# Two row buffers instead of four, and loops of four tiles instead of eight, in the expert stage of a decoder kernel

## The chip, the cores and the metric

The kernel runs on one core of a Trainium2 chip. The metric is the device time of one execution in microseconds (us). The chip's engines, as the profile names them: PE (TensorE, matrix products; PEld is its weight load), DVE (VectorE), ACT (ScalarE), POOL (GpSimd) and SP (SyncE, which here only issues DMAs). A `q` behind an engine's name (ACTq, DVEq) is its instruction sequencer: register work, waits and DMA issues.

## The reference

One post-norm decoder layer in float32 on x of 32 x 128 x 256: causal self-attention with 16 heads of 16, a retention-like cross attention to a context, and a mixture-of-experts feed-forward, each added to its input and layer-normalised. Only the last of the three matters here:

```python
hs = einsum('bsd,ndf->nbsf', x, sw1) + sb1           # one shared expert, for every row
shared_out = einsum('nbsf,nfd->bsd', swiglu(hs), sw2) + sb2.sum(0)
probs = softmax(x @ gate_w + gate_b)                 # 8 experts, the best 2 of each row
cw = weights of the top 2, zero for the others
hr = einsum('bsd,edf->ebsf', x, rw1) + rb1           # 256 -> 2 x 256
out_e = einsum('ebsf,efd->ebsd', silu(a) * b, rw2) + rb2   # a, b = halves of hr
return layernorm(x + shared_out + einsum('ebsd,bse->bsd', out_e, cw))
```

## The kernel before

The attention part (up to about 440 us) gates the rows as it goes and sends each row twice, with its two experts' weights and its row number, to a DRAM table `sent` that is sorted by expert. The expert stage then walks over that table in 71 tiles of 128 rows, each tile with one expert. The constant TILES is 71.

For tile i the work is, in this order: `load` (the tile `xg`, 128 x 261, from `sent`; issued by ACT), `turn_x` (PE transposes), `out_x` (ACT copies them to `xgT`), `hidden` (PE, four matmuls of 512 columns, L1014), `biased` (DVE adds the expert's bias, L1549), `silu` (ACT, L1202), `product` (POOL multiplies the halves, L650), `turn_h` (PE), `out_h` (ACT, L1212), `result` (PE, four matmuls of 256 columns, L1023), `out_y` (DVE adds the bias, result in `yg`, L1565), `weighted` (ACT scales the row by its gate weight and writes `yw`, L1218), and `add_rows` (POOL issues an indirect DMA that adds the 128 rows of `yw` to their places in a DRAM array, L666). There are two such arrays, `totals[0]` for even and `totals[1]` for odd tiles; two adds to one array are never in flight together. DVE also copies the row numbers of each tile into a column of `result_row` for that DMA (`rows_of`, L1560), and adds up the gate weight with POOL (`weight_parts`, L1554; `tile_weight`, L654).

The engines work on different tiles at the same time, in an order written out by hand. The order in turn i is:

- PE: turn_x(i+1), turn_h(i-1), result(i-2), hidden(i+1)
- DVE: biased(i), weight_parts(i), out_y(i-2), rows_of(i)
- ACT: out_x(i+1), silu(i), out_h(i-1), weighted(i-2), load(i+3)
- POOL: product(i), wait for yw, row numbers and the add of tile i-5, tile_weight(i), add_rows(i-3)

Each engine executes its own list strictly in order. What another engine or a DMA has done is waited for through semaphores. `row_added[0]` and `row_added[1]` count the finished adds of even and odd tiles, 16 per add; the helper `after(eng, sem, count)` is a wait that is left out where the count is a constant not above zero.

PE's turns stand in a loop with four turns in its body. Those of DVE, ACT and POOL stand in loops with eight turns in the body: eight turns ahead of the loop, seven rounds, seven turns behind it. `expert(i)` and `first_row(i)` read a number from a table in SBUF into a register: the expert of a tile, and its first row in `sent`.

`yw` has four places of 128 x 256 (it reuses the memory of `rot` of the attention part), `result_row` eight columns. So weighted(i-2) waits until the add of tile i-6 has landed (L1217), and rows_of(i) until that of tile i-8 has (L1559).

Behind the last add, SP loads both arrays back (L574), DVE joins them, and the last layer norm follows; the shared expert's work for half of the rows runs beside that.

Of the kernel before, what the change touches and what calls it, by code (L numbers as in the profile page):

```python
# [8 lines left out]
U32 = mybir.dt.uint32  # L9
# [83 lines left out]
def decoder_kernel(nc, x, ctx_turned, wqkv, xwq, xwk, xwv, gate_w, gate_b, sw1, sb1, sw2, sb2,  # L93
                   rw1, rb1, rw2, rb2, table_f32, table_bf16, x_turned, x_blocks, out):
    ctx = ExitStack()
    with ctx:
        def sb(name, shape, dt=F32):
            return ctx.enter_context(nc.sbuf_tensor(name, shape, dt))
# [157 lines left out]
        weight = sb("weight", [P, 4])  # L256
        result_row = sb("result_row", [P, 8], U32)
        xgT = sb("xgT", [P, 2, DC, P])
# [5 lines left out]
        yg = sb("yg", [P, 2, D])  # L264
        yw = rot[:, :, :, :].rearrange("p r m t -> p (r m t)").rearrange("p (s d) -> p s d", d=D)

# [317 lines left out]
        def _(eng):  # L584
# [62 lines left out]
            def product(i, r):  # L647
                eng.wait_ge(sil_set, i + 1)
                after(eng, gh_turned, i - 1)
                eng.tensor_tensor(gate_h[:, r, :], hid[:, r, FFN:2 * FFN], sil[:, r, :], ALU.mult).then_inc(gh_set, 1)  # L650
# [6 lines left out]
            def wait_rows(i, r, added):  # L657


                eng.wait_ge(yw_set, i + 1)  # L660
                eng.wait_ge(packet_row, i + 1)
                after(eng, row_added[r], 16 * added)

            def add_rows(slot):

                eng.indirect_dma_start(totals[slot % 2], bass.IndirectOffsetOnAxis(ap=result_row[:, slot:slot + 1], axis=0),  # L666
                                       yw[:, slot % 4, :], None, compute_op=ALU.add).then_inc(row_added[slot % 2], 16)

# [10 lines left out]
            add_rows(0)  # L679

            def tiles(k, ns=range(8)):
                for n in ns:
                    product(8 * k + n, n % 2)
                    wait_rows(8 * k + n - 3, (n + 1) % 2, 4 * k + (n - 3) // 2)
                    tile_weight(8 * k + n, n % 4)
                    add_rows((n - 3) % 8)

            tiles(0, range(4, 8))
            with eng.Fori(1, TILES // 8) as k:
                tiles(k)  # L690
            tiles(TILES // 8, range(TILES % 8))
            for i in range(TILES - 3, TILES):
                wait_rows(i, i % 2, i // 2)
                add_rows(i % 8)

# [388 lines left out]
        def _(eng):  # L1084
# [129 lines left out]
            def weighted(i, r, slot, added):  # L1214
                eng.wait_ge(yg_set, i + 1)
                eng.wait_ge(weight_set, i + 1)
                after(eng, row_added[r], 16 * (added - 1))  # L1217
                eng.activation(yw[:, slot, :], yg[:, r, :], ACT.Copy, scale=weight[:, slot:slot + 1]).then_inc(yw_set, 1)  # L1218

            def tiles(k, many=8):  # L1220
                first, last = isinstance(k, int) and k == 0, isinstance(k, int) and k > 0
                for n in range(many):
                    i = 8 * k + n
                    if not (last and n == many - 1):
                        out_x(i + 1, (n + 1) % 2)
                    silu(i, n % 2)
                    if not (first and n == 0):
                        out_h(i - 1, (n - 1) % 2)
                    if not (first and n < 2):
                        weighted(i - 2, n % 2, (n - 2) % 4, 4 * k + (n - 2) // 2)  # L1230
                    if not (last and n + 3 >= many):
                        load(i + 3, (n + 3) % 4)
# [3 lines left out]
            tiles(0)  # L1236
            with eng.Fori(1, TILES // 8) as k:
                tiles(k)
            assert TILES % 8 == 7
            tiles(TILES // 8, TILES % 8)  # L1240
            out_h(TILES - 1, (TILES - 1) % 2)

# [27 lines left out]
        def _(eng):  # L1270
# [287 lines left out]
            def rows_of(i, slot, added):  # L1558
                after(eng, row_added[slot % 2], 16 * added)  # L1559
                eng.tensor_copy(result_row[:, slot:slot + 1], xg[:, slot % 4, D:D + 1]).then_inc(packet_row, 1)  # L1560

# [7 lines left out]

            def tiles(k, many=8):  # L1570
                first = isinstance(k, int) and k == 0
                two_before, before = None, None
                for n in range(many):
                    i = 8 * k + n
                    this = expert(i)
                    biased(i, n % 2, this)
                    weight_parts(i, n % 4, 2 * k + n // 4 + 1)
                    if n < 2 and not first:
                        two_before = expert(i - 2)
                    if two_before is not None:  # L1580
                        out_y(i - 2, n % 2, two_before)
                    rows_of(i, n, 4 * k + n // 2 - 3)
                    two_before, before = before, this
                return two_before, before

            tiles(0)
            with eng.Fori(1, TILES // 8) as k:
                tiles(k)
            two_before, before = tiles(TILES // 8, TILES % 8)
            out_y(TILES - 2, TILES % 2, two_before)  # L1590
# [94 lines left out]
```

## Time and profile before

| | |
|---|---|
| time, median of 3 runs | 765.67 us (765.64 to 767.07) |
| the profiled execution: its own time | 767.07 us |
| its span (first to last instruction) | 765.0 us |
| expert stage, first to last add | 489.2 to 705.3 us |
| busy: PE, DVE, ACT, POOL | 92%, 62%, 59%, 49% of the span |
| granted TensorE clock, mean | 0.979 of full speed |

The busy shares are over the whole span, of which the expert stage is the third quarter. A row of the timeline gives the start (us from the span's start), the duration (us), engine, line, operation, output and inputs; in square brackets how long the engine had been idle before and what ended that idle time. "issue" means that the profile shows nothing for which the engine waited.

### The profile page before, as it was taken

What the parts mean: (1) busy time and instruction counts of PE and PEld (TensorE: products, weight loads), DVE (VectorE), ACT (ScalarE), POOL (GpSimd) and SP (SyncE); (2) the same over time, 40 slices, a digit from 0 to 9 for tenths busy, and PEclk for the clock granted to TensorE, in tenths of its full rate; (3) what the DMA queues carried; (4) which work ended last, traced back from release to release, by engine and by line L of the source; (5) the groups of instructions that cost most, each with busy time, mean ns of one, the idle gap of its engine ahead of it and who ended that gap; (6) DMA issues with size and microseconds to landing.
All of it is one profiled execution on the core that took longest, in us unless ns stands there. A gap on an engine that the chain in (4) does not pass through costs nothing.

```text
span 765.0 us, 19153 instructions
## 1 busy us (share of the span) xinstructions
PE 704.2 (92%) x5464; PEld 531.8 (70%) x5465; DVE 476.4 (62%) x1435; ACT 449.7 (59%) x1242; POOL 375.1 (49%) x524
## 2 busy tenths in 40 slices
PE   6977899899999999999997897899999999999973
PEld 5866788788888888888875554556565556665542
DVE  2545588788888889888866545344444444443575
ACT  0267788788888888888862221445444444453225
POOL 1001134235445545544545471577777777777212
PEclk9998999999999999999999999999999999999987
DMA  8743564523233323323454257545555555554963
GB/s 292 259 150 105 188 220 146 196 64 93 71 86 91 76 86 100 111 78 102 123 157 160 72 195 205 131 82 86 85 83 88 84 83 83 83 88 59 300 228 138
DMA packets 84778, 97.97 MB, mean 128 GB/s; under 512 B 12160, under 2 KB 76288, under 8 KB 83680
## 3 DMA queue, kind: packets, MB, share of 16 engines
q1 hardware_dynamic: 59728, 64.03, 27.5%
q0 software_dynamic: 14752, 23.53, 15.6%
q10 hardware_dynamic: 10224, 9.49, 4.7%
q8 instruction: 39, 0.64, 0.4%
q14 instruction: 35, 0.29, 0.1%
HBM read 55.90 MB, written 41.10 MB: 127 GB/s over the span
## 4 chain that ended last, share of the span: by engine, by line
PE 66%; DMA 7%; DVE 7%; issue 7%; SPq 6%; POOL 4%; ACT 2%; ACTq 1%; POOLq 0%; DVEq 0%
PE ps L1014 12%; PE ps L1023 6%; PE ps L777 6%; PE ps L874 4%; PE ps L765 4%; PE ps L742 4%; PE ps L787 4%; PE ps L745 3%; PE ps L898 3%; PE ps L877 3%; POOL total L666 3%; PE ps L817 3%; DMA attn_only<-in_ctx 2%; PE ps L1000 2%; PE ps L797 2%
## 5 line engine op out<-in xcount | busy, mean ns | idle before, releaser
L1089 ACT ACTIVATE prob<-ps,nmax 128x128 f32<-128x128 f32 x512 | 146.9, 379 | 29.6 <-DVE nmax L1288 29.6
L1014 PE MATMUL ps<-first_use,xgT 128*128 x284 | 133.8, 593 | 1.5 <-ACT xgT L1207 1.5
L666 POOL DMA_INDIRECT total<-rot,result_row x71 | 112.1, 1579 | 14.1 <-issue 12.8
L1549 DVE TENSOR_TENSOR tile_parts<-ps,attn_only 128x512 f32<-128x512 f32 x71 | 49.1, 692 | 90.0 <-PE ps L1014 90.0
L1288 DVE TENSOR_REDUCE nmax<-ps 128x4 f32<-128x512 f32 x128 | 82.2, 685 | 23.7 <-PE ps L765 22.7
L599 POOL TENSOR_TENSOR rot<-products 128x128 f32<-128x128 f32 x128 | 61.1, 498 | 64.9 <-DVE products L1298 64.7
L1096 ACT COPY pT<-ps 128x512 f32<-128x512 f32 x128 | 76.9, 601 | 20.6 <-PE ps L777 14.4
L777 PE MATMUL ps<-tf,prob 128*128 128x128 f32 x512 | 80.0, 280 | 6.1 <-ACT pT L1096 6.1
L623 POOL DMA_INDIRECT sent<-packets,pos x64 | 63.4, 990 | 36.9 <-PE ps L765 22.6
L1014 PEld LDWEIGHTS ps<-first_use,xgT 128*128 128x128 f32 x284 | 53.5, 190 | 40.1 <-issue 36.5
L650 POOL TENSOR_TENSOR tile_parts<-tile_parts 128x256 f32<-128x256 f32 x71 | 51.1, 720 | 57.2 <-ACT tile_parts L1202 57.2
L1023 PE MATMUL ps<-first_use,ghT 128*128 x284 | 73.5, 381 | 1.2 <-DVE yg L1565 0.6
L1207 ACT COPY xgT<-ps 128x256 f32<-128x256 f32 x71 | 26.5, 373 | 76.6 <-PE ps L1000 76.6
L777 PEld LDWEIGHTS ps<-tf,prob 128*128 128x128 f32 x512 | 60.1, 143 | 12.9 <-issue 5.0
L1565 DVE TENSOR_TENSOR yg<-ps,attn_only 128x256 f32<-128x256 f32 x71 | 30.1, 425 | 48.1 <-PE ps L1023 48.1
L797 PE MATMUL ps<-prob,sw_sb 128*128 128x512 f32 x128 | 57.4, 595 | 0.9 <-DVE tile_parts L1402 0.9
L1218 ACT ACTIVATE rot<-yg,weight 128x256 f32<-128x256 f32 x71 | 36.0, 508 | 35.9 <-DVE yg L1565 35.9
L1023 PEld LDWEIGHTS ps<-first_use,ghT 128*128 128x128 f32 x284 | 48.3, 190 | 5.5 <-issue 1.8
L1000 PEld LDWEIGHTS ps<-tf,xg 128*128 128x128 f32 x142 | 17.4, 140 | 49.8 <-issue 40.1
L636 POOL TENSOR_TENSOR rstd<-mv,neg_half 128x1 f32<-128x1 f32 x32 | 17.6, 550 | 67.6 <-DVE mv L1306 67.6
L1298 DVE TENSOR_TENSOR products<-ps,tf 128x256 f32<-128x256 f32 x128 | 46.2, 404 | 5.8 <-PE ps L877 1.8
L632 POOL TENSOR_TENSOR rstd<-mv,neg_half 128x1 f32<-128x1 f32 x32 | 18.0, 562 | 56.3 <-DVE mv L1306 56.3
(140 smaller groups left out, 1443.2 us busy)
## 6 DMA issues: line engine op xcount, KB each, us to landing
xg<-sent ACTq DMA_DIRECT2D x68, 130.5 KB, 2.1
first_use<-total SPq DMA_DIRECT2D x12, 512.0 KB, 8.6
total<-zeros POOLq DMA_DIRECT2D x1, 4224.0 KB, 17.9
k_dram<-first_use SPq DMA_DIRECT2D x4, 1024.0 KB, 4.4
attn_only<-in_x_turned SPq DMA_DIRECT2D x32, 128.0 KB, 3.2
attn_only<-k_dram SPq DMA_DIRECT2D x256, 16.0 KB
attn_only<-in_x SPq DMA_DIRECT2D x32, 128.0 KB, 2.9
attn_only<-in_ctx SPq DMA_DIRECT2D x32, 128.0 KB, 2.8
```

The lines of the kernel that those rows point to most:

```text
L599: eng.tensor_tensor(rot[:, t % 2, m + e, :], ra[:, t % 2, m + e, :], rb[:, t % 2, m + 1 - e, :], ALU.add).then_inc(done, 1)
L623: eng.indirect_dma_start(sent, bass.IndirectOffsetOnAxis(ap=pos[:, t, j:j + 1], axis=0), packets[:, t % SLOTS, :], None).then_inc(sent_in[ ...
L650: eng.tensor_tensor(gate_h[:, r, :], hid[:, r, FFN:2 * FFN], sil[:, r, :], ALU.mult).then_inc(gh_set, 1)
L666: eng.indirect_dma_start(totals[slot % 2], bass.IndirectOffsetOnAxis(ap=result_row[:, slot:slot + 1], axis=0), yw[:, slot % 4, :], None, c ...
L777: mm = eng.transpose(PROBT[:, n * P:(n + 1) * P], prob[:, t % 2, 4 * u + n, :], ident)
L797: mm = eng.matmul(ps[:, bank + half, :].rearrange("p (b t) -> p b t", b=QB), sw1_sb[:, c, cols:cols + P], x2T4[:, q % EARLY, :, c, :], sta ...
L1014: mm = eng.matmul(ps[:, r, :], xgT[:, r, c, :], rw1_sb[:, bass.ds(e * (DC * 2 * FFN) + c * 2 * FFN, 2 * FFN)], start=(c == 0), stop=(c == ...
L1023: mm = eng.matmul(ps[:, 4 + r, 0:D], ghT[:, r, c, :], rw2_sb[:, bass.ds(e * (FFN // P * D) + c * D, D)], start=(c == 0), stop=(c == FFN // ...
L1089: ins = eng.activation(prob[:, t % 2, 4 * u + n, :], SCORE[u][:, n * P:(n + 1) * P], ACT.Exp, bias=nmax[:, t % 2, 4 * u + n:4 * u + n + 1])
L1096: eng.copy(pT[:, u, :, :].rearrange("p n t -> p (n t)"), PROBT).then_inc(pT_set, 1)
L1288: eng.tensor_reduce(nmax[:, t % 2, 4 * u:4 * u + 4], SCORE[u].rearrange("p (h j) -> p h j", j=P), AX_X, ALU.max, negate=True).then_inc(max ...
L1549: eng.tensor_tensor(hid[:, r, :], ps[:, r, :], rb_h[:, bass.ds(e * (2 * FFN), 2 * FFN)], ALU.add).then_inc(hid_set, 1)
```

## The change

The weighted rows `yw` get two places instead of four, now in the memory of `oT`, and `result_row` four columns instead of eight. The waits follow: weighted(i-2) now waits for the add of tile i-4, rows_of(i) for that of tile i-4. The loops of DVE, ACT and POOL get four turns in the body instead of eight: four turns ahead (POOL: the same first four, without the four that followed), 16 rounds, three turns behind. PE's and SP's lists are as they were, and each engine does the same operations in the same order.

```diff
-        result_row = sb("result_row", [P, 8], U32)
+        result_row = sb("result_row", [P, 4], U32)
...
-        yw = rot[:, :, :, :].rearrange("p r m t -> p (r m t)").rearrange("p (s d) -> p s d", d=D)
+        yw = oT[:, :, :].rearrange("p x t -> p (x t)").rearrange("p (r d) -> p r d", r=2)
...
             def add_rows(slot):
...
-                                       yw[:, slot % 4, :], None, compute_op=ALU.add).then_inc(row_added[slot % 2], 16)
+                                       yw[:, slot % 2, :], None, compute_op=ALU.add).then_inc(row_added[slot % 2], 16)
...
-            def tiles(k, ns=range(8)):
-                for n in ns:
-                    product(8 * k + n, n % 2)
-                    wait_rows(8 * k + n - 3, (n + 1) % 2, 4 * k + (n - 3) // 2)
-                    tile_weight(8 * k + n, n % 4)
-                    add_rows((n - 3) % 8)
-
-            tiles(0, range(4, 8))
-            with eng.Fori(1, TILES // 8) as k:
-                tiles(k)
-            tiles(TILES // 8, range(TILES % 8))
+            with eng.Fori(1, TILES // 4) as k:
+                for n in range(4):
+                    product(4 * k + n, n % 2)
+                    wait_rows(4 * k + n - 3, (n + 1) % 2, 2 * k + (n - 3) // 2)
+                    tile_weight(4 * k + n, n)
+                    add_rows((n + 1) % 4)
+            for i in range(TILES // 4 * 4, TILES):
+                product(i, i % 2)
+                wait_rows(i - 3, (i - 3) % 2, (i - 3) // 2)
+                tile_weight(i, i % 4)
+                add_rows((i - 3) % 4)
             for i in range(TILES - 3, TILES):
                 wait_rows(i, i % 2, i // 2)
-                add_rows(i % 8)
+                add_rows(i % 4)
...
             def weighted(i, r, slot, added):
                 eng.wait_ge(yg_set, i + 1)
                 eng.wait_ge(weight_set, i + 1)
-                after(eng, row_added[r], 16 * (added - 1))
-                eng.activation(yw[:, slot, :], yg[:, r, :], ACT.Copy, scale=weight[:, slot:slot + 1]).then_inc(yw_set, 1)
+                after(eng, row_added[r], 16 * added)
+                eng.activation(yw[:, r, :], yg[:, r, :], ACT.Copy, scale=weight[:, slot:slot + 1]).then_inc(yw_set, 1)
...
-                        weighted(i - 2, n % 2, (n - 2) % 4, 4 * k + (n - 2) // 2)
-                    if not (last and n + 3 >= many):
+                        weighted(i - 2, n % 2, (n - 2) % 4, 2 * k + (n - 2) // 2)
+                    if not last:
                         load(i + 3, (n + 3) % 4)
...
-            with eng.Fori(1, TILES // 8) as k:
+            with eng.Fori(1, TILES // 4) as k:
                 tiles(k)
-            assert TILES % 8 == 7
-            tiles(TILES // 8, TILES % 8)
+            assert TILES % 4 == 3
+            tiles(TILES // 4, TILES % 4)
...
-                eng.tensor_copy(result_row[:, slot:slot + 1], xg[:, slot % 4, D:D + 1]).then_inc(packet_row, 1)
+                eng.tensor_copy(result_row[:, slot:slot + 1], xg[:, slot, D:D + 1]).then_inc(packet_row, 1)
...
-                    i = 8 * k + n
+                    i = 4 * k + n
...
-                    rows_of(i, n, 4 * k + n // 2 - 3)
+                    rows_of(i, n, 2 * k + n // 2 - 1)
...
-            with eng.Fori(1, TILES // 8) as k:
+            with eng.Fori(1, TILES // 4) as k:
                 tiles(k)
-            two_before, before = tiles(TILES // 8, TILES % 8)
+            two_before, before = tiles(TILES // 4, TILES % 4)
```

## Rows read from the trace of the kernel before

**Rows 1.** Stretches: us; busy us of PE, PEld, DVE, ACT, POOL; granted clock; DMA.

```profile
560.00:630.00 70.00, 68.43 (x268) 41.76 (x267) 28.82 (x90) 34.47 (x90) 54.20 (x68) 1.00 0.53 85
```

**Rows 2.** The chain that ended last, turns 25 to 27: start us, us, what.

```profile
559.60 0.87 PE ps L1023 x4
...
562.62 0.86 PE ps L1023 x4
```

**Rows 3.** Timeline of turns 26 to 28, the rows on the new lap.

```profile
561.18 0.51 ACT L1218 ACTIVATE rot<-yg,weight 128x256 f32<-128x256 f32 x1 [0.47 <-DVE yg L1565]
561.58 1.58 POOL L666 DMA_INDIRECT total<-rot,result_row  x1 [0.16 <-issue]
...
562.03 0.34 ACTq L1197 DMA_DIRECT2D xg<-sent  x1
...
562.34 0.69 DVE L1549 TENSOR_TENSOR tile_parts<-ps,attn_only 128x512 f32<-128x512 f32 x1 [1.22 <-PE ps L1014]
...
562.47 0.37 ACT L1207 COPY xgT<-ps 128x256 f32<-128x256 f32 x1 [0.78 <-PE ps L1000]
...
563.06 0.42 ACT L1202 ACTIVATE tile_parts<-tile_parts 128x256 f32<-128x256 f32 x1 [0.22 <-DVE tile_parts L1549]
...
563.57 0.72 POOL L650 TENSOR_TENSOR tile_parts<-tile_parts 128x256 f32<-128x256 f32 x1 [0.41 <-ACT tile_parts L1202]
...
564.00 0.14 DVE L1560 CAST result_row<-xg 128x1 uint32<-128x1 f32 x1
564.12 0.51 ACT L1218 ACTIVATE rot<-yg,weight 128x256 f32<-128x256 f32 x1 [0.38 <-DVE yg L1565]
...
564.59 1.58 POOL L666 DMA_INDIRECT total<-rot,result_row  x1 [0.16 <-issue]
...
565.99 0.37 ACT L1207 COPY xgT<-ps 128x256 f32<-128x256 f32 x1 [1.36 <-PE ps L1000]
...
566.25 0.42 ACT L1202 ACTIVATE tile_parts<-tile_parts 128x256 f32<-128x256 f32 x1
```

**Rows 4.** The line of the row adds (L666).

```profile
L666 POOL DMA_INDIRECT total<-rot,result_row x71: 1550/1580/1631, 489.2 to 705.3; - x71
...
DMA to landing us min/median/max: 3.7/3.8/4.7
```

**Rows 5.** The chain at the end of the expert stage.

```profile
698.86 3.77 DMA total<-rot,result_row
...
702.69 0.69 issue
...
705.30 3.81 DMA total<-rot,result_row
709.13 0.36 SPq L574
```

**Rows 6.** Timeline of POOL, second add of the stage.

```profile
492.04 1.58 POOL L666 DMA_INDIRECT total<-rot,result_row  x1 [0.17 <-issue]
```

**Rows 7.** Register work of DVE at L1568, in the same columns as rows 4.

```profile
L1568 DVEq FUSED_REGOPS  x150: 53/190/206, 472.8 to 695.5; - x150
L1568 DVEq TENSOR_LOAD <-tile_expert x87: 299/309/628, 472.2 to 695.0; - x87
```

**Rows 8.** Timeline of DVE, biased of turn 9 and the pause before it.

```profile
505.92 0.69 DVE L1549 TENSOR_TENSOR tile_parts<-ps,attn_only 128x512 f32<-128x512 f32 x1 [1.13 <-PE ps L1014]
```

**Rows 9.** Timeline of ACT and POOL where their loops close (turns 23, 24).

```profile
552.55 0.34 ACTq L1197 DMA_DIRECT2D xg<-sent  x1
553.39 0.37 ACT L1207 COPY xgT<-ps 128x256 f32<-128x256 f32 x1 [1.16 <-PE ps L1000]
553.86 0.42 ACT L1202 ACTIVATE tile_parts<-tile_parts 128x256 f32<-128x256 f32 x1
...
554.44 0.72 POOL L650 TENSOR_TENSOR tile_parts<-tile_parts 128x256 f32<-128x256 f32 x1 [0.66 <-ACT tile_parts L1202]
```

**Rows 10.** Stretches, as rows 1: the ramp of the expert stage.

```profile
474.00:489.20 15.20, 12.42 (x42) 6.56 (x42) 4.37 (x14) 4.91 (x14) 3.51 (x9) 1.00 0.64 196
```

More of the change, by code:

```diff
@@ L1216, in weighted, with tiles @@
                 eng.wait_ge(weight_set, i + 1)
-                after(eng, row_added[r], 16 * (added - 1))
-                eng.activation(yw[:, slot, :], yg[:, r, :], ACT.Copy, scale=weight[:, slot:slot + 1]).then_inc(yw_set, 1)
-            def tiles(k, many=8):
+                after(eng, row_added[r], 16 * added)
+                eng.activation(yw[:, r, :], yg[:, r, :], ACT.Copy, scale=weight[:, slot:slot + 1]).then_inc(yw_set, 1)
+            def tiles(k, many=4):
                 first, last = isinstance(k, int) and k == 0, isinstance(k, int) and k > 0
                 for n in range(many):
-                    i = 8 * k + n
+                    i = 4 * k + n
                     if not (last and n == many - 1):
@@ L1568, in expert, with tiles @@
                 return eng.value_load(tile_expert[0:1, bass.ds(i, 1)], min_val=0, max_val=NE - 1)
-            def tiles(k, many=8):
+            def tiles(k, many=4):
                 first = isinstance(k, int) and k == 0
@@ L1573, in tiles @@
                 for n in range(many):
-                    i = 8 * k + n
+                    i = 4 * k + n
                     this = expert(i)
                     biased(i, n % 2, this)
-                    weight_parts(i, n % 4, 2 * k + n // 4 + 1)
+                    weight_parts(i, n, k + 1)
                     if n < 2 and not first:
```

## The prediction, made before the change was run

> **What bounds the kernel now.** I read the page's tenths first: in the expert stage, the third quarter of the span, PE is at nine tenths or more and no other engine above seven. The stretches agree [rows 1]: 68.4 of 70 us on PE, 54.2 on POOL, 34.5 on ACT, 28.8 on DVE, at the full clock of 2.4 GHz. The chain of waits says the same. It runs almost without a break over PE's L1023 and L1014, and the same step comes back 3.02 us later (559.60 to 562.62) [rows 2]. So a turn costs what PE has to do, 3.02 us, plus about 0.11 on average for the end of PE's own loop and late tiles: from 492.04 to 698.86 [rows 5, 6] are 66 turns, 206.8 us, 3.13 us each.
>
> The row adds are nowhere on that chain until the very end. There the chain shows what one costs: issued at 698.86, landed 3.77 us later, and the next add that must wait for it starts after 0.69 us more; the last one, issued at 705.30, lands 3.81 us later, and SP goes on at 709.13 [rows 5]. All 71 take 3.7 to 4.7 us from issue to landing, median 3.8 [rows 4]. That clock starts with the DMA instruction, whose own 1.58 us on POOL lie inside it. The question of this change is which engine now stands still until an add lands.
>
> **Part 1: two places for yw, four for result_row.** Take the add of tile 23, issued at 561.58 [rows 3]; it lands at 565.4. Before, only the add of tile 25, two turns on, had to wait for it. Now weighted(25), which ran at 564.12, and rows_of(27), which ran at 564.00, must wait for it too: 1.3 and 1.4 us too late. Two queues stop. Behind weighted stand, on ACT, the load of tile 30, out_x(29) and silu(28). Behind rows_of stands, on DVE, biased(28), for which silu(28) waits. POOL's product(28) waits for silu(28), and only behind product(28) may POOL issue the add of tile 25. That add is the one for which weighted(27) will wait. So there is now a closed lap from add to add, two tiles on, and it takes two turns. Its length decides, not the 1.3 us of the first delay.
>
> The lap over ACT: 3.8 landing [rows 4], 0.05 to wake (a guess near the 0.02 to 0.06 that SP and POOL took [rows 5]), 0.85 from weighted to load (561.18 to 562.03), 0.44 from load to out_x (to 562.47), 0.26 from out_x to silu (565.99 to 566.25, the pair with no other wait between them), 0.51 from silu to product (563.06 to 563.57), 1.02 from product to add (to 564.59) [rows 3]. Sum 6.93 us, 3.47 a turn.
>
> The lap over DVE: 3.8 and 0.05 again, then from rows_of to biased, then 0.72 from biased to silu (562.34 to 563.06) [rows 3], 0.51 and 1.02. The trace does not show the step from rows_of to biased unhindered: it holds the copy of 0.14, the reading of the expert's number (0.31) and the register work on it (0.19) [rows 7], so at least 0.64; and at most the 0.14 and the 1.13 of idle time before biased where PE ended that idle time, 1.27 [rows 8]. With the few short waits and address steps between them I take 0.95, nearer to the register work, since ACT's similar step from weighted to load fits into 0.85 [rows 3]. Sum 7.05 us, 3.53 a turn; the ends give 6.74 and 7.37. The two laps share the landing and the way from silu on, so the longer decides: 7.05.
>
> Since 3.53 exceeds PE's 3.02, PE is no longer late anywhere. Its own loop end, and tiles that come late from `sent`, now fall into about half a microsecond of slack each turn and cost nothing.
>
> **Part 2: loops of four turns.** Each of the three engines now closes its loop every four turns, 17 times instead of 8. Before, this was hidden behind PE. On ACT the load to out_x takes 0.84 us where the loop closes (552.55 to 553.39) against 0.44 elsewhere, so it costs 0.40; product follows silu there by 0.58 (553.86 to 554.44) against 0.51 [rows 9]. The end of the loop lies between weighted and the next out_x on ACT, between rows_of and the next biased on DVE, and between add and product on POOL (where it has idle time to hide in). I price DVE's like ACT's, 0.40. Its bounds are nothing and 0.84, the whole of ACT's pause [rows 9]. They fall into the same lap, side by side, so one lap in two over a boundary takes 7.05 + 0.40 + 0.08 = 7.53. Even and odd tiles have a lap each, but ACT, DVE and POOL do them alternately and in order, so the slower sets the pace: four turns cost 7.05 + 7.53 = 14.58 us, 3.65 a turn.
>
> The shorter code, the other memory for yw and the smaller result_row add no instruction to any turn; I price them at nothing. That fewer instructions are fetched could only save where the sequencers are late, and the rows of the stage show none but PE's.
>
> **The sum.** The first add, at 489.2 [rows 4], now holds up weighted and rows_of of turn 4 when it lands at 493.0, but the add of turn 4 itself is as before. From 492.04 on there are 66 turns: 16 times 14.58 and one lap of 7.05, 240.3 us, against 206.8: +33.5. At the end, from the add of tile 67 to that of tile 70: before 705.30 - 698.86 = 6.44 [rows 5]. Now the add of tile 68 goes out some 1.9 later (the instruction's 1.58 and a short pause), lands 3.8 later, then weighted(70) takes 0.51 with 0.05 to wake, and some 0.75 pass to the issue as in [rows 5]: 7.0, so +0.6. The final norm starts with the last landing and is as before. Together +34.1. On the profiled execution's 767.07 us (span 765.0 and 2.1 around it) that is 801.2; this execution was 1.4 above the median of 765.67, so on the median's footing it is 799.8. I say **800 us**, 4.5% slower.
>
> Its own range: at the low end, landing 3.7, the DVE step short and loop ends hidden: 6.83 a lap, 33 laps, 225.4, which is +19.2 with the 0.6 of the end and about 785. At the high end, landing 3.9, the DVE step 1.27 and 0.84 for the loop end: laps of 7.47 and 8.39, 16 x 15.86 + 7.47 = 261.2, which is +55 with the 0.6 of the end and about 821. Not all of these will be at one end, so 784 to 819.
>
> **The rivals.**
>
> The landing is in time (not slower). If the adds landed within 2.5 us of issue (564.12 - 561.58 [rows 3]), weighted would not wait; with rows_of 2.4. PE would go on setting the turn, the loop ends would hide as now, and the time would be 766, a little less if smaller loops save a late fetch. Against it: the shortest of 71 landings took 3.7 [rows 4]. The Trainium skill (DMA: Bandwidth & Descriptors, "Anatomy of one DMA — SWDGE (gpsimd) path") puts a DMA from POOL at about 2.0 us plus its bytes over 436 GB/s, for these 128 KB an estimated 2.3 us; counted from the start of the instruction that would be exactly this rival. The trace's 3.8 decides against it, unless the 2.3 us start where the instruction's 1.58 us end. It would also come out so if the new waits did not do what they say.
>
> Every delay adds up (much slower). If nothing overlapped, each turn would get the 1.3 us of the first one, 67 x 1.3 = +87: 853. For it: ACT, DVE, POOL and PE are each in order, and the wait stands in two of them. Against: no lap of dependences is that long; those that I find end at 7.1 to 7.5 for two turns.
>
> The clock (much slower). PE would be busy 3.02 of 3.65 us, 83%. If the chip then granted 1.2 GHz instead of 2.4 for the whole stage, PE's 3.02 would become up to 6.04, and 67 turns (6.04 - 3.13) x 67 = +195: 961. Against it: in the ramp PE was busy 12.42 of 15.2 us, 82%, with gaps, at the full 2.4 GHz [rows 10]. The Trainium skill (TensorE: Matmul & The Clock Gate, "A second HAM failure mode: psum-queue depth-cycling") tells of a kernel whose clock swung because PE paused shortly between groups of matmuls, which is what each turn would now have. The ramp speaks against that here.
>
> **How the numbers follow.** The forecast with its own range 0.85; beyond it in the same mechanism (a third lap longer than both, or a cheaper one) 0.05; landing in time 0.05; all delays add up 0.03; clock 0.02. Runs of one kernel differ by 0.2% (765.64 to 767.07), which is what a measurement of it can tell from no change. Landing in time splits into 0.03 within 0.2% and 0.02 faster; all the rest is slower, 0.95. The range of 784 to 819 leaves out some 0.15 to 0.2.
>
> **What would show it.** In the changed kernel: weighted waits for the DMA of `total` in nearly every turn, about 1 us or more, and so does DVE before rows_of or biased; adds are issued 3.5 us apart, with one longer distance in every four; PE idles some 0.5 us a turn; landing still 3.8; the clock stays at 1.00; the stage before 489 us and the final phase are unchanged. It is wrong if adds stay at 3.1 us (landing in time), if the distance is above 4, if only one of the two engines ever waits (then the lap over the other is the shorter), or if turns at a loop's end are no longer than others (then part 2 costs nothing and the time is about 793).

## The result and the profile after

The changed kernel takes 803.36 us (median of 4 runs, 799.6 to 815.94) against 766.12 us for the kernel before (median of 4, 765.64 to 767.07). The ratio is 1.047, 95% interval 1.042 to 1.052: 4.7% slower; 800 us and 4.5% were predicted. The run of 815.94 us was in a slower state of the chip at a lower granted clock (0.970); it is in the median of 803.36 but not in the ratio, which stands for about 802 us. The profiled execution took 801.57 us.

From the page of the kernel after: the span and the busy shares, the chain by engine, and the group of the weighted copy (busy us, mean ns, idle us before it and what ended them).

```profile
span 799.7 us, 19370 instructions
PE 710.9 (89%) x5464; PEld 527.2 (66%) x5465; DVE 480.7 (60%) x1435; ACT 449.2 (56%) x1242; POOL 374.1 (47%) x524
...
PE 45%; issue 14%; DMA 13%; POOL 9%; DVE 8%; SPq 4%; ACT 3%; DVEq 1%; ACTq 1%; POOLq 1%
...
L1217 ACT ACTIVATE oT<-yg,weight 128x256 f32<-128x256 f32 x71 | 36.1, 508 | 81.7 <-DMA total<-oT,result_row 78.9
```

The stretch of [rows 1] in the kernel after, and the 66 turns from its second to its 68th add:

```profile
560.00:630.00 70.00, 60.41 (x228) 34.82 (x228) 26.13 (x77) 29.60 (x77) 46.02 (x57) 1.00 0.45 72
489.56:732.94 243.38, 211.80 (x790) 120.13 (x790) 90.51 (x265) 101.43 (x263) 161.45 (x198) 1.00 0.45 71
```

PE falls from 68.43 to 60.41 of 70 us and no other engine takes its place: all are busy for less of the time. That is the look of a loop of waits, not of a slower engine. The waits say where it closes (kernel after, expert stage; us in total, times, longest):

```profile
ACT oT L1217 <- DMA total<-oT,result_row: 78.9, 64, 2.3
...
POOL tile_parts L650 <- ACT tile_parts L1201: 70.2, 65, 2.2
DVE result_row L1559 <- DMA total<-oT,result_row: 65.3, 59, 1.8
DVE tile_parts L1548 <- PE ps L1013: 34.3, 33, 1.4
```

Both new waits are there, in 64 and 59 of 71 turns. POOL's 70 us for silu are the same delay, passed on. The last row shows that PE has not dropped out: in 33 turns `biased` still waited for PE last (before: 67 turns, 81.5 us). The adds are as before: kernel after, all instructions of L666, then their landings (compare [rows 4]).

```profile
L666 POOL DMA_INDIRECT total<-oT,result_row x71: 1550/1580/1631, 486.4 to 739.5; - x71
...
DMA to landing us min/median/max: 3.6/3.8/4.4
```

One lap over a loop end and one without, from the chain of the kernel after (start us, us, what):

```profile
556.50 3.80 DMA total<-oT,result_row
560.33 0.05 DVE result_row L1559
...
560.71 0.32 DVEq L1567
...
561.63 0.70 DVE tile_parts L1548
...
562.43 0.42 ACT tile_parts L1201
...
563.02 0.05 POOL tile_parts L650
...
564.05 1.57 POOL total L666
...
566.90 1.58 POOL total L666
...
571.06 4.00 DMA total<-oT,result_row
```

Read the first column down: an add goes out at 556.50, DVE wakes for the row numbers at 560.33, biased, silu and product follow, and the next add of the same array goes out at 564.05, 7.55 us on. The next one follows at 571.06, 7.01 us on. [rows 2] repeated on PE every 3.02 us; in the chain from 556 to 571 us of this kernel PE does not appear. The timeline of the kernel after shows the second lap's end:

```profile
567.81 0.15 DVE L1559 CAST result_row<-xg 128x1 uint32<-128x1 f32 x1 [1.42 <-DMA total<-oT,result_row]
567.89 0.51 ACT L1217 ACTIVATE oT<-yg,weight 128x256 f32<-128x256 f32 x1 [1.84 <-DMA total<-oT,result_row]
...
568.80 0.69 DVE L1548 TENSOR_TENSOR tile_parts<-ps,attn_only 128x512 f32<-128x512 f32 x1 [0.84 <-issue]
...
569.52 0.42 ACT L1201 ACTIVATE tile_parts<-tile_parts 128x256 f32<-128x256 f32 x1
...
570.03 0.71 POOL L650 TENSOR_TENSOR tile_parts<-tile_parts 128x256 f32<-128x256 f32 x1 [1.54 <-ACT tile_parts L1201]
...
571.06 1.58 POOL L666 DMA_INDIRECT total<-oT,result_row  x1 [0.16 <-issue]
...
571.83 0.69 DVE L1548 TENSOR_TENSOR tile_parts<-ps,attn_only 128x512 f32<-128x512 f32 x1 [0.97 <-PE ps L1013]
```

The last row belongs to the other array's lap (add at 566.90, next at 574.09, 7.19 us). There PE's `hidden` ended the wait of `biased`, 1.12 us after rows_of instead of 0.99. That `hidden` had itself waited for out_x, which stood behind the late weighted. So the laps of the other array run partly over ACT and PE; whether that sets the pace is tested below.

Where the 34.7 us of span went (765.0 to 799.7), by the starts of the adds: the second add 492.04 to 489.56, -2.5; the 66 turns behind it 206.8 to 243.4, +36.6; the three last adds 6.44 to 6.56, +0.1; what follows the last add 59.7 to 60.2, +0.5.

### The profile page after: what moved, and what is told of

Its sections match the earlier page's. It is cut to its first block, busy times and chain, and to the rows that moved or that the text cites. A ratio compares the mean times of both kernels' runs of the same rounds, so it can differ in the third digit from the quotient of the medians.

```text
span 799.7 us, 19370 instructions
## 1 busy us (share of the span) xinstructions
PE 710.9 (89%) x5464; PEld 527.2 (66%) x5465; DVE 480.7 (60%) x1435; ACT 449.2 (56%) x1242; POOL 374.1 (47%) x524
## 4 chain that ended last, share of the span: by engine, by line
PE 45%; issue 14%; DMA 13%; POOL 9%; DVE 8%; SPq 4%; ACT 3%; DVEq 1%; ACTq 1%; POOLq 1%
DMA total<-oT,result_row 9%; POOL total L666 7%; PE ps L776 5%; PE ps L764 4%; PE ps L873 4%; PE ps L786 4%; PE ps L741 4%; PE ps L876 3%; PE ps L744 3%; PE ps L897 3%; PE ps L816 2%; PE ps L796 2%; PE ps L883 2%; PE ps L935 2%; DVE products L1297 2%
## 5 line engine op out<-in xcount | busy, mean ns | idle before, releaser
L1013 PE MATMUL ps<-first_use,xgT 128*128 x284 | 137.3, 606 | 26.9 <-ACT xgT L1206 26.7
L666 POOL DMA_INDIRECT total<-oT,result_row x71 | 112.1, 1579 | 14.3 <-issue 12.5
L1013 PEld LDWEIGHTS ps<-first_use,xgT 128*128 128x128 f32 x284 | 50.7, 189 | 77.3 <-issue 75.7
L1287 DVE TENSOR_REDUCE nmax<-ps 128x4 f32<-128x512 f32 x128 | 82.1, 684 | 23.5 <-PE ps L764 22.4
L599 POOL TENSOR_TENSOR rot<-products 128x128 f32<-128x128 f32 x128 | 61.1, 498 | 63.1 <-DVE products L1297 63.0
L1095 ACT COPY pT<-ps 128x512 f32<-128x512 f32 x128 | 76.7, 599 | 20.1 <-PE ps L776 14.5
L1217 ACT ACTIVATE oT<-yg,weight 128x256 f32<-128x256 f32 x71 | 36.1, 508 | 81.7 <-DMA total<-oT,result_row 78.9
L623 POOL DMA_INDIRECT sent<-packets,pos x64 | 63.4, 990 | 37.0 <-PE ps L764 22.7
L1559 DVE CAST result_row<-xg 128x1 uint32<-128x1 f32 x71 | 10.9, 153 | 65.6 <-DMA total<-oT,result_row 65.3
L636 POOL TENSOR_TENSOR rstd<-mv,neg_half 128x1 f32<-128x1 f32 x32 | 17.6, 550 | 67.5 <-DVE mv L1305 67.5
```

The lines of the kernel that those rows point to most:

```text
L599: eng.tensor_tensor(rot[:, t % 2, m + e, :], ra[:, t % 2, m + e, :], rb[:, t % 2, m + 1 - e, :], ALU.add).then_inc(done, 1)
L623: eng.indirect_dma_start(sent, bass.IndirectOffsetOnAxis(ap=pos[:, t, j:j + 1], axis=0), packets[:, t % SLOTS, :], None).then_inc(sent_in[ ...
L1013: mm = eng.matmul(ps[:, r, :], xgT[:, r, c, :], rw1_sb[:, bass.ds(e * (DC * 2 * FFN) + c * 2 * FFN, 2 * FFN)], start=(c == 0), stop=(c == ...
L1095: eng.copy(pT[:, u, :, :].rearrange("p n t -> p (n t)"), PROBT).then_inc(pT_set, 1)
L1287: eng.tensor_reduce(nmax[:, t % 2, 4 * u:4 * u + 4], SCORE[u].rearrange("p (h j) -> p h j", j=P), AX_X, ALU.max, negate=True).then_inc(max ...
```

## The experiments

All twelve were profiled. "66 turns" is the time from the start of the second add to that of the 68th in the profiled execution: 206.8 us before, 243.4 after. The kernel before, run beside them, had medians of 765.7 to 767.3 us, its single runs 760.8 to 773.3. Ratios are to it, with the 95% interval.

### Each wait alone

**The row numbers' late wait alone** (kernel after with four places for yw again; ACT's second four turns also stand ahead of the loop):

```diff
-        yw = oT[...]                                # two places
+        yw = rot[...]                               # four places
...
-                after(eng, row_added[r], 16 * added)
-                eng.activation(yw[:, r, :], ...)
+                after(eng, row_added[r], 16 * (added - 1))
+                eng.activation(yw[:, slot, :], ...)
```

> Loops of four turns as in the changed kernel, result_row with four columns, but yw with its four places again: only rows_of on DVE has a late wait. Theory (the longer of two parallel laps decides, and it is DVE's: 7.05 us, 7.5 over a loop end): nearly all of the loss stays, 66 turns in 240 to 244 us and about 800 us in all, and ACT's row L1217 no longer waits for the DMA. Rival (the two places for yw are the cause, the row numbers come along for free): 66 turns back to about 207 us, 766 us. Rival (the delays of both queues add up): about half of the loss, some 783 us.

Measured: 801.01 us, ratio 1.044 (1.038 to 1.051), 66 turns in 240.2 us. ACT no longer waits for a landing, DVE does:

```profile
DVE result_row L1560 <- DMA total<-rot,result_row: 79.6, 54, 2.7
ACT tile_parts L1201 <- DVE tile_parts L1549: 69.4, 54, 3.1
```

**The weighted rows' late wait alone** (kernel before with two places for yw, loops of eight):

```diff
-        yw = rot[...]
+        yw = oT[...]
...
-                after(eng, row_added[r], 16 * (added - 1))
+                after(eng, row_added[r], 16 * added)
```

> The kernel before with two places for yw alone: loops of eight, result_row with eight columns. Only weighted on ACT has a late wait. Theory: the lap over ACT decides, 6.93 us, with 8 loop ends of 0.48: 33 x 6.93 + 8 x 0.48 = 232.5 us for the 66 turns against 206.8, so +26 and about 792 us. Rival (DVE's wait alone is the cause): 766 us. Rival (delays add up): half of the loss, 783 us.

Measured: 795.46 us, ratio 1.039 (1.033 to 1.044), 66 turns in 237.1 us. The lap over ACT is there to be seen, here over a loop end (chain of this kernel):

```profile
554.61 3.74 DMA total<-oT,result_row
558.46 0.06 ACT oT L1218
...
559.30 0.34 ACTq L1197
...
560.14 0.05 ACT xgT L1207
...
560.41 0.43 ACT tile_parts L1202
...
561.00 0.05 POOL tile_parts L650
...
562.02 1.57 POOL total L666
```

It takes 7.41 us, which is the prediction's 6.93 and 0.48 for the loop end. The 66 turns took 4.6 us more than I expected, though: their mean lap is 7.19. Most of it is the landing: from an add to the weighted that it releases it took 3.94 us on average, not 3.85, some 3 us in 33 laps. In this kernel ACT also waits for PE's transposes in 39 turns, 32.4 us in all, but from weighted to silu it took 1.69 us on average where the prediction's terms give 1.65, which is 1.3 us in 33 laps at most.

**Both late waits, loops of eight** (the above, and four columns with the wait two adds earlier):

```diff
-                    rows_of(i, n, 4 * k + n // 2 - 3)
+                    rows_of(i, n, 4 * k + n // 2 - 1)
```

> Both late waits (two places for yw, four columns of result_row) but loops of eight turns: part 1 of the change without part 2. Theory: laps of 7.05, 8 of them with 0.48 more: 236.5 us for the 66 turns, +30 and about 796 us; that is 4 us less than the changed kernel and 4 more than with yw alone. Rival (the shorter loops cost nothing): as the changed kernel, 800. Rival (the loops are most of the cost): below 780.

Measured: 801.16 us, ratio 1.045 (1.042 to 1.049), 66 turns in 239.4 us, 2.9 more than expected. With loops of eight the weighted rows' wait alone costs 30.3 us in the 66 turns and both waits 32.6; with loops of four the row numbers' wait alone costs 33.3 and both 36.6. They do not add, since they are two ways round the same lap; the second adds 2.3 or 3.3 us. Loops of four in place of eight cost the rest, 243.4 - 239.4 = 4.0 us. By the prediction's terms it was 16 laps with 0.48 less the 8 that loops of eight keep, 3.8. The 4.0 rests on two profiled executions and on the laps over a loop end that the chain shows (7.55 against 7.01); the ratios, 1.045 and 1.047, overlap and do not tell the two kernels apart.

### Neither wait, loops of four

**No late wait** (four places for yw, and the row numbers copied one turn later, for which the add awaited has then landed; ACT's and DVE's second four turns stand ahead of the loop):

```diff
+                    rows_of(i - 1, (n - 1) % 4, 2 * k + (n - 1) // 2 - 1)
...
-                    rows_of(i, n, 2 * k + n // 2 - 1)
```

> Loops of four turns with four columns of result_row, but four places for yw, and rows_of of a tile moved one turn later on DVE, so that the add it waits for was issued two turns earlier: part 2 of the change with no late wait. (ACT and DVE do one more round of turns ahead of their loops.) Theory (loop ends hide behind PE while no wait is late): 66 turns in about 207 us, 766 us within 0.3%. Rival (each loop end costs its 0.4 us anyway): 9 more of them, 4 us, 770; or up to 17 x 0.48 = 8 us, 774.

Measured: 766.32 us (10 runs), ratio 0.998 (0.995 to 1.002), 66 turns in 207.4 us. The 66 turns in this kernel:

```profile
490.60:698.00 207.40, 203.38 (x791) 123.32 (x790) 86.25 (x264) 101.65 (x263) 161.52 (x199) 1.00 0.51 83
```

PE is busy 98% again. The 66 turns are 0.6 us longer than before, so as long as PE sets the turn the shorter loops cost next to nothing. Without the late waits no loss can be told.

### Opening the lap and keeping the waits

**The add ahead of the product** (kernel after; the only edit is POOL's order):

```diff
                 for n in range(4):
-                    product(4 * k + n, n % 2)
                     wait_rows(4 * k + n - 3, (n + 1) % 2, 2 * k + (n - 3) // 2)
-                    tile_weight(4 * k + n, n)
+                    tile_weight(4 * k + n - 1, (n - 1) % 4)
                     add_rows((n + 1) % 4)
+                    product(4 * k + n, n % 2)
```

> The changed kernel with POOL's order turned round: in turn i the add of tile i-3 is issued ahead of product(i) instead of behind it (tile_weight comes one turn later, to stand between the wait and the DMA). All waits of the change are kept. Theory (the lap closes only because the add stands behind product on POOL): the way from silu over product to the add drops out of the lap; what is left, landing 3.8, weighted 0.51 and some 0.7 to the issue, is 5.1 us for two turns, less than PE's 6.04, so 66 turns fall back to about 207 us, 766 us in all, with the buffers of the change. Rival (a landing of 3.8 us waited for in the turn costs its delay whatever the order on POOL): 66 turns stay above 230 us, 790 or more. Rival (product comes late behind the DMA's 1.58 us and PE waits for it): 3.2 to 3.3 us a turn, 772 to 780.

Measured: 772.45 us (10 runs), ratio 1.009 (1.005 to 1.013), 66 turns in 210.4 us. 33 of the 36.6 us are back with the same two small buffers and the same two waits: the order on POOL is what closes the lap. It is not all back, though. A turn takes 3.19 us and the time is 772.45, which is not the 766 of the theory but the edge of the last rival (3.2 to 3.3 us, 772 to 780), by which the product now comes late behind the add's 1.58 us on POOL. An add no longer queues behind the product of a later tile, so the landing it follows cannot delay it by way of DVE and ACT. The stretch of [rows 1] in this kernel:

```profile
560.00:630.00 70.00, 67.28 (x264) 40.72 (x263) 28.20 (x88) 32.84 (x87) 54.88 (x67) 1.00 0.53 83
```

**The same order in the kernel before** (does the order gain by itself?):

```diff
-                    product(8 * k + n, n % 2)
                     wait_rows(8 * k + n - 3, (n + 1) % 2, 4 * k + (n - 3) // 2)
-                    tile_weight(8 * k + n, n % 4)
+                    tile_weight(8 * k + n - 1, (n - 1) % 4)
                     add_rows((n - 3) % 8)
+                    product(8 * k + n, n % 2)
```

> The kernel before with POOL's order turned round in the same way. Theory: nothing waits for a landing there, so the 66 turns stay at 207 us and the time within 0.3%; at most the end gains, since the add of tile 67 no longer stands behind the product of tile 70: 0 to 1.5 us. Rival (product late behind the DMA's 1.58 us): 1 to 2% slower.

Measured: 768.83 us (10 runs), ratio 1.002 (0.999 to 1.006), 66 turns in 208.9 us. It gains nothing and costs 2.0 us in the 66 turns; so 2.0 of the 3.6 us by which 210.4 exceeds 206.8 come with this order even where nothing waits late, and about 1.6 are left for the small buffers and the loops of four (3.6 by the medians). The part from the 68th to the last add was 8.0 us in both kernels with this order, against 6.25 to 7.1 elsewhere, where I had expected a gain. The trace of this kernel shows why. product(70) now starts 1.54 us behind the 68th add (701.66 after 700.12), where in the kernel before it started 1.03 us ahead of it. From product(70) on the rest is fixed: out_h(70) 3.43 us later (705.09), behind it on ACT weighted(69) (705.36), and only then the add of tile 69 (706.14) and the last one (708.14).

**The load ahead of weighted** (kernel after; this takes the load out of ACT's lap only):

```diff
-                    if not (first and n < 2):
-                        weighted(i - 2, n % 2, (n - 2) % 4, 2 * k + (n - 2) // 2)
                     if not last:
                         load(i + 3, (n + 3) % 4)
+                    if not (first and n < 2):
+                        weighted(i - 2, n % 2, (n - 2) % 4, 2 * k + (n - 2) // 2)
```

> The changed kernel with load(i+3) ahead of weighted(i-2) on ACT, so that the 0.84 us for the load (register work and issue) fall into the wait for the landing and out of the lap over ACT. Theory: the lap over DVE is untouched and decides, 66 turns 241 to 244 us against 243.4. Rival (ACT's lap is the one that decides): 33 laps 0.8 shorter, 217 us or less.

Measured: 805.51 us (2 runs), ratio 1.049 (1.042 to 1.056), 66 turns in 243.5 us. Shortening the lap over ACT changes nothing: the lap over DVE is the one that decides, as the prediction had it. It also answers for PE: `biased` now waits for PE in 13 turns, 10.9 us in all, instead of 33 turns and 34.3 us, and the pace is the same. PE's part in the laps of the other array filled time and did not set it.

**The lap over DVE opened, the one over ACT shortened** (kernel after; the load first, and the row numbers one turn later, when their add has landed):

```diff
                     if not last:
                         load(i + 3, (n + 3) % 4)
+                    if not (first and n < 2):
+                        weighted(...)
...
+                    rows_of(i - 1, (n - 1) % 4, 2 * k + (n - 1) // 2 - 1)
...
-                    rows_of(i, n, 2 * k + n // 2 - 1)
```

> As after_load_first, and rows_of of a tile one turn later on DVE as in l4_no_late_wait: both buffers as small as in the change, loops of four, POOL's order unchanged. (DVE does one more round of turns ahead of its loop.) Only weighted still waits late. Theory: the lap over ACT is now 3.8 to 3.9 landing, 0.05, some 0.6 from weighted to out_x, 0.26, 0.51, 1.02: 6.25 to 6.35 us, and 6.7 over a loop end, so 3.15 to 3.25 a turn; PE's 3.13 is about as long. 66 turns 208 to 216 us, 767 to 775. Rival (any late wait costs its delay): above 230.

Measured: 770.65 us (10 runs), ratio 1.005 (1.002 to 1.008), 66 turns in 210.1 us. The small buffers and loops of four are all still there. DVE waits for a landing only once before rows_of. Its waits:

```profile
ACT oT L1217 <- DMA total<-oT,result_row: 109.4, 69, 2.5
DVE tile_parts L1548 <- PE ps L1013: 87.8, 67, 2.0
```

ACT waits for landings for 109.4 us, where it waited 78.9 in the kernel after, and the kernel is 33 us faster. DVE waits for PE again, as it should where PE is the bound. ACT's lap is still closed here, but at the expected 6.25 to 6.35 us it is about as long as two of PE's turns (6.27 in the kernel before), and the mean from add to add is 6.37. The sum of a wait says nothing about what it costs; whether the lap that it closes is longer than the bound does.

### Lengthening the lap, and lengthening beside it

**One more addition on DVE inside the lap** (kernel after; 128x512, between rows_of and biased; `spare` is idle memory):

```diff
                     this = expert(i)
+                    eng.tensor_tensor(spare[...], tf[:, 0:512], tf[:, 512:1024], ALU.add)
                     biased(i, n % 2, this)
```

> The changed kernel with one more DVE instruction in each turn, an addition of 128x512 in SBUF that nobody reads (about 0.69 us by the row of L1549), between the reading of the expert's number and biased, inside the lap over DVE. Theory: it lengthens each lap, which is two turns, by 0.45 (the register steps that follow overlap with it) to 0.69, so 33 laps give +15 to +23 and 66 turns 258 to 266 us. Rival (every delay on a waiting engine counts each turn): +46, 289 us. Rival (DVE is not on the lap, ACT is): +0 to +12.

Measured: 823.54 us (2 runs), ratio 1.076 (1.066 to 1.086), 66 turns in 259.0 us, +15.6. The instruction takes 0.69 us; 15.6 over 33 laps is 0.47 a lap. The lap's terms show that this is not all DVE's step. From rows_of to biased a plain lap takes 1.35 us instead of 0.99: 0.36 more and not 0.69, since part of the addition runs beside the register work that biased needs anyway. On average over all laps that step grew by 0.26 only (from 1.16 to 1.41), as `biased` no longer waits for PE in between; the way from an add to rows_of grew by 0.20 (3.89 to 4.09). Why the landings came later I do not know, so the size of 0.47 met the expected 0.45 to 0.69 in part by luck.

**The same addition outside the lap** (ahead of rows_of, where DVE stands waiting in the kernel after):

```diff
+                    eng.tensor_tensor(spare[...], tf[:, 0:512], tf[:, 512:1024], ALU.add)
                     rows_of(i, n, 2 * k + n // 2 - 1)
```

> The same extra instruction, but ahead of rows_of, where DVE stands idle for the landing anyway (0.76 to 1.5 us in most turns). Theory: hidden, 66 turns within 2 us of the changed kernel's 243.4. Rival (DVE's own work per turn matters): as much as in the lap.

Measured: 821.07 us (2 runs), ratio 1.073 (1.065 to 1.080), 66 turns in 257.9 us. A clear miss: +14.5 where I had expected nothing. The groups of this kernel (500 to 700 us; busy us and mean ns, idle us before) show why:

```profile
L651 POOL TENSOR_TENSOR tile_parts<-tile_parts 128x256 f32<-128x256 f32 x51 | 44.7, 876 | 45.2 <-ACT tile_parts L1202 44.9
L655 POOL TENSOR_TENSOR weight<-weight_part,xg 128x1 f32<-128x1 f32 x51 | 25.3, 495 | 0.0
...
L1582 DVE TENSOR_TENSOR products<-tf 128x512 f32<-128x512 f32 x51 | 47.2, 926 | 0.0
```

POOL's product takes 0.88 us here and 0.72 in the kernel after, its tile_weight 0.50 against 0.19, and the addition itself 0.93 against 0.69 in the run above. The addition now runs at the same moment as POOL's two instructions, and those are in the lap: (0.876 - 0.720) + (0.495 - 0.185) = 0.47 us a lap, times 33 is 15.4 against the 14.5 measured. The timeline of this kernel shows both orders:

```profile
561.70 0.68 DVE L1582 TENSOR_TENSOR products<-tf 128x512 f32<-128x512 f32 x1
561.86 1.11 POOL L651 TENSOR_TENSOR tile_parts<-tile_parts 128x256 f32<-128x256 f32 x1 [0.91 <-ACT tile_parts L1202]
...
570.13 0.72 POOL L651 TENSOR_TENSOR tile_parts<-tile_parts 128x256 f32<-128x256 f32 x1 [0.96 <-ACT tile_parts L1202]
570.26 1.15 DVE L1582 TENSOR_TENSOR products<-tf 128x512 f32<-128x512 f32 x1
570.82 0.63 POOL L655 TENSOR_TENSOR weight<-weight_part,xg 128x1 f32<-128x1 f32 x1
```

Whichever of the two starts first keeps its pace, and the other is held up.

**The same place, one operand from PSUM:**

```diff
+                    if not isinstance(k, int):
+                        eng.tensor_tensor(spare[...], ps[:, 7, :], tf[:, 0:512], ALU.add)
                     rows_of(i, n, 2 * k + n // 2 - 1)
```

> The control again, after the extra instruction ahead of rows_of cost as much as the one inside the lap. There it had two operands in SBUF and ran beside POOL's product, which took 1.11 us instead of 0.72, and product is on the lap. Now the extra instruction of 128x512 takes one operand from PSUM (a bank that is not in use) and one from SBUF, as L1549 does, in the 64 turns of the loop. Theory (off the lap it is hidden; the first control failed because product was slowed): product back to 0.72, 66 turns 242 to 246 us. Rival (DVE's own work per turn matters, wherever it stands): 255 us or more again.

Measured: 803.11 us (2 runs), ratio 1.046 (1.041 to 1.051), 66 turns in 243.8 us. The same two groups:

```profile
L651 POOL TENSOR_TENSOR tile_parts<-tile_parts 128x256 f32<-128x256 f32 x55 | 39.8, 724 | 58.3 <-ACT tile_parts L1202 58.3
...
L1583 DVE TENSOR_TENSOR products<-ps,tf 128x512 f32<-128x512 f32 x55 | 37.4, 681 | 0.0
```

Now the 0.68 us a turn cost 0.4 us in 66 turns. Beside the lap, DVE has room; inside it, an addition of the same length costs 15.6 us. Two things differ between these runs besides the place: here the addition stands in the 64 turns of the loop only, and it reads PSUM. An addition with an operand from PSUM inside the lap was not run.

### A version that beats both kernels

**PE's loop of eight turns in the kernel before.** PE is the bound there, and its own loop end is in every fourth turn:

```diff
-            def tiles(k, many=4):
+            def tiles(k, many=8):
...
-            with eng.Fori(1, TILES // 4) as k:
+            with eng.Fori(1, TILES // 8) as k:
```

> The kernel before with eight turns in the body of PE's loop, as on the other engines; nothing else. It tests the reading of the kernel before: PE sets the pace and loses time at the end of its loop of four. Theory: 9 loop ends fewer at 0.25 to 0.4 us, 66 turns 203 to 205 us against 206.8, and 0.3 to 0.5% faster, about 763. Rival (the pauses are those of the other engines' loops or of late tiles): no change within 0.2%.

Measured: 763.07 us (12 runs), ratio 0.994 (0.990 to 0.997), 66 turns in 203.8 us, 3.1 less than before. The gain is small, 0.6%, but the interval excludes none at all. The cost of a loop end depends on whose it is: on PE the halved number of them gave 3.1 us, on DVE, ACT and POOL twice as many cost 0.6 behind PE (207.4 against 206.8) and 4.0 inside the lap.

## Why the prediction was right, and where it was off

**Which wait ends last, and the lap: right.** The closed way from add to add two tiles on is the mechanism. Either late wait alone brings nearly all of the loss (240.2 and 237.1 us against 206.8). Taking the product out of the lap, with both waits kept, takes the loss away (210.4), and so does moving the row numbers so that only ACT's shortened lap is left (210.1). The lap over DVE decides, not the one over ACT (243.5 with the load moved). Its length came out term by term in the laps of one array, from the chain above:

| | predicted | plain lap, 564.05 | over a loop end, 556.50 |
|---|---|---|---|
| landing and wake | 3.85 | 3.76 | 3.83 |
| rows_of to biased | 0.95 (loop end +0.40) | 0.99 | 1.30 |
| biased to silu | 0.72 | 0.72 | 0.80 |
| silu to product | 0.51 (loop end +0.08) | 0.51 | 0.59 |
| product to add | 1.02 | 1.03 | 1.03 |
| sum | 7.05 / 7.53 | 7.01 | 7.55 |

**The loop end: right in sum.** It costs 0.31 on DVE, not 0.40, since I had priced DVE's like ACT's; the 0.08 missing came back between biased and silu, where ACT closes its loop. The prediction's "one longer distance in every four" was wrong in its picture: distances alternate, 2.85, 4.16, 3.03, 4.52 us and so on. Two adds, one of each array, go round nearly together and each follows its own lap, so short and long ones come in turn. Only the sum of four matters: these four make the predicted 14.6, over the 66 turns it is 14.75.

**The sum over 66 turns: the term of the landing and the steps behind it was mis-sized.** 243.4 against 240.3, +3.1; the mean lap is 7.38, not 7.28. From add to rows_of it is 3.89 on average where I had 3.85: I took the median for the mean, and landings go up to 4.4. That is 1.3 us in 33 laps. From product to add it is 1.06 where I had 1.02, another 1.2, and nearly all of that comes from a few laps, as the one from 571.06, where it took 1.50. The other three terms, averaged over the laps, are 1.16, 0.75 and 0.52 where mine make 1.14, 0.72 and 0.55 with their share of loop ends, together some 0.3 us. That 1.16 comes out so near is in part luck: it averages the plain 0.99 and 1.30 of one array with 1.05 to 1.5 of the other, where `biased` waited for PE.

**The end of the stage: over by 0.45, one term.** From the 68th to the last add I had forecast 7.0; it took 6.56, against 6.44 before. The chain of the kernel after:

```profile
732.95 1.57 POOL total L666
...
734.82 3.79 DMA total<-oT,result_row
...
738.72 0.52 ACT oT L1217
739.50 3.62 DMA total<-oT,result_row
```

1.9 to the add of tile 68, 3.8 for its landing, 0.1 to weighted(70): as predicted. But from weighted(70) to the last add it is 0.78 in all, where I had 0.51 for the instruction and 0.75 behind it. The 0.75 was the pause from a landing to the next issue [rows 5], which holds more than the 0.27 from ACT's end to the issue.

**The total is nearer than its parts.** The stage began 2.5 us earlier in the profiled execution, which the change cannot have done: the shift comes early in the attention part (first row of L599 at 70.8 us instead of 72.6, first row of L623 at 172.2 instead of 174.6), and over the profiled executions of this study whose code up to there is the same, the second add lies anywhere from 488.0 to 492.0. It cancelled most of the +3.1. That the profiled execution, 801.57 us, is so near the 801.2 of the forecast is luck. Likewise the 0.2% that I named as what a measurement can tell from no change was too narrow: single runs of the kernel before in the later comparisons span 760.8 to 773.3 us, 1.6%, so that effects of half a per cent needed ten runs.

**What hides what: right for the pace, with two details off.** "PE is no longer late anywhere" is not so: `biased` waited for PE in 33 turns, but in slack. And PE was busy 86% of the stretch, not 83%: 60.41 us in 70/3.69 = 19.0 turns are 3.18 us a turn, where I had 3.02. Of that, 0.04 was there before (68.43 us in 70/3.13 = 22.4 turns are 3.06), since the 3.02 is one step of the chain and not the busy time of a turn. The matmuls of `hidden` (L1013) took 606 ns on average instead of 593, which is 0.05 for the four of a turn; the rest is open. Weighted waited in 64 turns of 71, rows_of in 59. The expert stage, called the third quarter of the span ahead of the result, lies at 64 to 92% of it in the kernel before (489.2 to 705.3 of 765.0 us).

**The rivals.** Landing in time: no landing was under 3.6 us. The Trainium skill (DMA: Bandwidth & Descriptors, "Anatomy of one DMA — SWDGE (gpsimd) path") gives a fixed 2.0 us and the bytes over 436 GB/s, an estimate of 2.3 us here. The measured 3.8 from the start of POOL's instruction leave 2.2 behind the instruction's 1.58, so it fits only counted from the instruction's end. Every delay adds up: the turn is 3.69 us, not 4.4. The clock: with PE busy 211.8 of 243.4 us and 32 pauses of up to 1.3 us in which `hidden` waited for out_x, the granted clock stayed at 1.00, that is 2.4 GHz, over the whole stage. The risk drawn from the Trainium skill (TensorE: Matmul & The Clock Gate, "A second HAM failure mode: psum-queue depth-cycling") did not show here.

## What to carry to other kernels

When a buffer is made smaller, do not price the first delay that its wait brings. Follow everything queued behind the waiting instruction until you either leave the circle or come back to the issue of the same kind of DMA; if you come back, add up the lap, divide by the turns it covers, and compare with what the busiest engine needs per turn. Two late waits on one lap cost little more than one; a late wait whose lap was no longer than two turns of the busiest engine cost little here (3.3 us in 66 turns), however large its total; and the cheapest cure may be the order in one queue, as the add ahead of the product was here, and not the memory.

## What the hardware showed that I had not expected

An addition on VectorE with both operands in SBUF and an element-wise operation on GpSimd that reads SBUF hold each other up when they run at the same moment, and it is the later one that pays. In the run with the addition ahead of rows_of, GpSimd's 128x256 product kept its 0.72 us where it started first (0.76 on average, 43 times), and VectorE's 128x512 addition then took 0.88 to 1.15 us instead of 0.69; where the addition started first (20 times) it took 0.68, and the product 1.10 to 1.26. GpSimd's 128x1 addition, started while VectorE's ran, ended within 0.06 us of its end, 0.63 to 0.87 us after its own start; elsewhere it takes 0.19. On average that made 0.88, 0.93 and 0.50 us of 0.72, 0.69 and 0.19. With one operand in PSUM at the same place they took 0.72 and 0.68: no slowing. The Trainium skill (GPSIMD Engine Reference, "8. Key points") says that GpSimd shares its SBUF interfaces with VectorE and names two SBUF inputs as a case of contention; the traces agree. An instruction put into idle time is free only if it disturbs nothing that runs beside it.
